# Self-attention that takes x already transposed from the host, in place of transposing it on TensorE

## The edit

The host also passes x with tokens and features exchanged (`xt`). SyncE loads each group's 128 x 2 x 512 block of it into a tile `xt_in` with two transfers, which takes the place of the tile `x_in`, of the same size. The eight transposes of x per group go from TensorE's order. ScalarE copies the high half from `xt_in`, in the same places of its order, and VectorE subtracts it from `xt_in`. With no transposes in the two banks, the shift of the turn for pair 7 goes. The load of the next group's block waits for the low halves instead of for the transposes. The second load of x, for the residual (`x_res`), stays.

```diff
-    return ab_bank[(3 * p + job + (2 if p == 7 else 0)) % 2]
+    return ab_bank[(3 * p + job) % 2]
 # SyncE
-    sp.dma_start(x_in[:, :, :], x_g[0]).then_inc(x_in_loaded, 16)
+    def load_xt(g):
+        for c in range(KC):
+            sp.dma_start(xt_in[:, c, :].rearrange("p (b t) -> p b t", b=GB), xt_g[g, c]).then_inc(xt_loaded, 16)
+
+    load_xt(0)
...
-    sp.wait_ge(xt_done, 2 * g + 2)
-    sp.dma_start(x_in[:, :, :], x_g[g + 1]).then_inc(x_in_loaded, 16)
+    sp.wait_ge(xt_lo_ready, 2 * g + 2)
+    load_xt(g + 1)
 # TensorE, in pair 6 of a group
-    pe.wait_ge(x_in_loaded, 16 * (g + 2))
-    pe.wait_ge(k_ready, k + 2)
-    transpose_x(0, turn(p, 3))
     transpose_probs(k, 1, head)
     project_out(k, (p - 1) % PAIRS)
-    pe.wait_ge(v_ready, k + 2)
-    transpose_x(1, turn(p, 4))
 # TensorE, before the first group
     pe.wait_ge(const_loaded, 32)
-    pe.wait_ge(x_in_loaded, 16)
-    transpose_x(0, turn(6, 3))
-    transpose_x(1, turn(6, 4))
     pe.wait_ge(w_lo_ready, 1)
 # ScalarE
-    act.wait_ge(xt_done, count)
-    nc.scalar.activation(xt_hi[:, c, :], src[:, 0:T], ACT.Copy).then_inc(xt_hi_ready, 1)
+    nc.scalar.activation(xt_hi[:, c, :], xt_in[:, c, :], ACT.Copy).then_inc(xt_hi_ready, 1)
...
+    act.wait_ge(xt_loaded, 32 * (g + 2))
+    split_x(0)
     keep_pt1(k)
+    split_x(1)
 # VectorE
-    nc.vector.tensor_tensor(xt_lo[:, c, :], src[:, 0:T], f32(xt_hi[:, c, :]), ALU.subtract)
+    nc.vector.tensor_tensor(xt_lo[:, c, :], xt_in[:, c, :], f32(xt_hi[:, c, :]), ALU.subtract)
```

More of the change, by code:

```diff
@@ L73, in refine_root, with self_attention @@
     return last
-def self_attention(nc, x_dram, wq_dram, wkv_dram, wo_dram, bo_dram, ident_dram, out_dram):
+def self_attention(nc, x_dram, xt_dram, wq_dram, wkv_dram, wo_dram, bo_dram, ident_dram, out_dram):
     B, S, D = x_dram.shape
@@ L90, in self_attention @@
     x_g = x_dram.rearrange("(g b) s d -> g s b d", b=GB)
+    xt_g = xt_dram.rearrange("(g b) (c p) t -> g c p b t", b=GB, p=P)
     out_g = out_dram.rearrange("(g b) s d -> g s b d", b=GB)
@@ L107, in self_attention @@
         ident = sb("ident", [P, P])
-        x_in = sb("x_in", [P, GB, D])
+        xt_in = sb("xt_in", [P, KC, T])
         x_res = sb("x_res", [P, GB, D])
@@ L126, in self_attention @@
         y_bank = [bank("y_bank0"), bank("y_bank1")]
-        x_in_loaded, x_res_loaded, stored = sem("x_in_loaded"), sem("x_res_loaded"), sem("stored")
+        xt_loaded, x_res_loaded, stored = sem("xt_loaded"), sem("x_res_loaded"), sem("stored")
         w_loaded = [sem("w_loaded0"), sem("w_loaded1")]
@@ L131, in self_attention @@
         w_hi_ready, w_lo_ready = sem("w_hi_ready"), sem("w_lo_ready")
-        xt_done, q_done, k_done, v_done = sem("xt_done"), sem("q_done"), sem("k_done"), sem("v_done")
+        q_done, k_done, v_done = sem("q_done"), sem("k_done"), sem("v_done")
         s_done, pv_done, wo_done = sem("s_done"), sem("pv_done"), sem("wo_done")
@@ L198, in _ @@
         def _(pe):
[L199 to L202, removed]
             def xt(c, cols=slice(0, T)):
@@ L292, in group @@
                         project_v((p + 1) % 8, turn(p, 2))
-                    if p == 6 and not last_group:
-                        pe.wait_ge(x_in_loaded, 16 * (g + 2))
-                        pe.wait_ge(k_ready, k + 2)
-                        transpose_x(0, turn(p, 3))
                     transpose_probs(k, 1, head)
@@ L325, in _, with split_x @@
         def _(act):
-            def split_x(count, c, src):
-                act.wait_ge(xt_done, count)
-                nc.scalar.activation(xt_hi[:, c, :], src[:, 0:T], ACT.Copy).then_inc(xt_hi_ready, 1)
+            def split_x(c):
+                nc.scalar.activation(xt_hi[:, c, :], xt_in[:, c, :], ACT.Copy).then_inc(xt_hi_ready, 1)
             def keep_v(count, job, src):
@@ L359, in group @@
                     if p == 6 and not last_group:
-                        split_x(2 * g + 3, 0, turn(p, 3))
+                        act.wait_ge(xt_loaded, 32 * (g + 2))
+                        split_x(0)
                     keep_pt1(k)
                     if p == 6 and not last_group:
-                        split_x(2 * g + 4, 1, turn(p, 4))
-            split_x(1, 0, turn(6, 3))
-            split_x(2, 1, turn(6, 4))
+                        split_x(1)
+            act.wait_ge(xt_loaded, 32)
+            split_x(0)
+            split_x(1)
             for i, (_, hi, _) in enumerate(weights):
@@ L375, in _, with split_x @@
         def _(dve):
-            def split_x(count, c, src):
+            def split_x(count, c):
                 dve.wait_ge(xt_hi_ready, count)
-                nc.vector.tensor_tensor(xt_lo[:, c, :], src[:, 0:T], f32(xt_hi[:, c, :]), ALU.subtract).then_inc(xt_lo_ready, 1)
+                nc.vector.tensor_tensor(xt_lo[:, c, :], xt_in[:, c, :], f32(xt_hi[:, c, :]), ALU.subtract).then_inc(xt_lo_ready, 1)
             def keep_q(count, src):
@@ L460, in group @@
                     if p == 6 and not last_group:
[L461 to L465, removed]
+                        split_x(2 * g + 3, 0)
+                        split_x(2 * g + 4, 1)
+            split_x(1, 0)
+            split_x(2, 1)
             for i, (_, hi, lo) in enumerate(weights):
@@ L1591, in _, with decoder_layer @@
                 inverse_root(2 * (G - 1) + j)
-def decoder_layer(nc, x, ctxt, wq, wkv, wo, bo, xwq_t, xwk_t, xwv_t, xwo_t, q_norm, k_norm, gate, up, down, rope, ident, out):
+def decoder_layer(nc, x, xt, ctxt, wq, wkv, wo, bo, xwq_t, xwk_t, xwv_t, xwo_t, q_norm, k_norm, gate, up, down, rope, ident, out):
     x1 = nc.dram_tensor("x1", list(x.shape), F32).ap()
     x2 = nc.dram_tensor("x2", list(x.shape), F32).ap()
-    self_attention(nc, x, wq, wkv, wo, bo, ident, x1)
+    self_attention(nc, x, xt, wq, wkv, wo, bo, ident, x1)
     cross_attention(nc, x1, ctxt, xwq_t, xwk_t, xwv_t, xwo_t, q_norm, k_norm, rope, ident, x2)
@@ L1619 @@
     ins = {
-        "x": x, "ctxt": np.transpose(ctx_1024, (0, 2, 1)), "wq": L0_attn_Wq, "wkv": L0_attn_Wkv, "wo": L0_attn_Wo, "bo": L0_attn_bo,
+        "x": x, "xt": np.transpose(x, (0, 2, 1)), "ctxt": np.transpose(ctx_1024, (0, 2, 1)), "wq": L0_attn_Wq, "wkv": L0_attn_Wkv, "wo": L0_attn_Wo, "bo": L0_attn_bo,
         "xwq_t": np.transpose(L0_xattn_Wq), "xwk_t": np.transpose(L0_xattn_Wk),
```

## The program it belongs to

```python
def self_attn(x, Wq, Wkv, Wo, bo):           # 16 heads of 64
    q = x @ Wq                               # (64,128,256) @ (256,1024)
    k, v = split(x @ Wkv, 2, axis=-1)
    probs = softmax(q_h @ k_h.T * 64 ** -0.5)    # per sequence and head
    return concat_heads(probs @ v_h) @ Wo + bo
x = layernorm(x + self_attn(x, Wq, Wkv, Wo, bo))
x = layernorm(x + cross_attn(x, ctx_1024, ...))  # 16 heads of 16, RMS norm and rope on q and k
x = layernorm(x + ffn(x, ...))                   # SiLU gate, both sides rounded to blocks of fp4
```

## Where the time went without the edit

| what | value |
|---|---|
| time, median of 3 runs | 2790.19 us (2788.53 to 2791.99) |
| the profiled execution | 2791.05 us, span 2788.3 us |
| PE (TensorE matmuls) busy over the span | 2420.6 us, 87% |
| DVE (VectorE) busy | 1838.0 us, 66% |
| ACT (ScalarE) busy | 1357.7 us, 49% |
| POOL (GpSimd) busy | 1208.7 us, 43% |
| last matmul on x of self-attention begins | 1167 us |

### One profiled run, no edit

The page is one execution under the profiler, slowest core; times in us unless marked ns, Lnnn a source line. Parts: engine busy times, 40 slices in busy tenths (PEclk is TensorE's granted clock), DMA queues, the critical chain, the costliest instruction groups (busy, mean ns, idle before and its releaser), DMA issues. The chain is left out here.

```text
span 2788.3 us, 55076 instructions
## 1 busy us (share of the span) xinstructions
PE 2420.6 (87%) x18850; PEld 1987.3 (71%) x18850; DVE 1838.0 (66%) x3427; ACT 1357.7 (49%) x4487; POOL 1208.7 (43%) x2292
## 2 busy tenths in 40 slices
PE   7999999999999999957787778778777399999997
PEld 6888888888888888735565556556555277777776
DVE  4555555555555555547767776776776688888886
ACT  4545554555455545435555555555555233343333
POOL 1223323332333233245555555555553256666665
PEclk9999999999999999978888888888888599999999
DMA  2000000000000000020111111111110111111111
GB/s 87 16 23 23 23 23 23 23 23 23 18 13 23 23 23 23 16 63 27 45 30 34 42 30 38 38 30 41 34 30 20 62 34 45 45 45 45 45 47 32
DMA packets 102112, 92.33 MB, mean 33 GB/s; under 512 B 6960, under 2 KB 101040, under 8 KB 102064
## 3 DMA queue, kind: packets, MB, share of 16 engines
q1 hardware_dynamic: 102064, 91.71, 10.6%
HBM read 66.52 MB, written 25.17 MB: 33 GB/s over the span
## 5 line engine op out<-in xcount | busy, mean ns | idle before, releaser
L501 POOL TENSOR_TENSOR a_probs<-a_probs,a_rsum 128x512 f32<-128x512 f32 x256 | 266.7, 1042 | 790.3 <-DVE a_rsum L398 790.3
L338 ACT ACTIVATE a_probs<-a_s_bank,a_neg_max 128x128 f32<-128x128 f32 x1024 | 360.3, 377 | 321.2 <-DVE a_neg_max L439 321.2
L698 PE MATMUL c_t_bank<-c_ident,c_probs 128*128 128x128 f32 x1024 | 222.5, 356 | 207.3 <-DVE c_pt L882 202.0
L698 PEld LDWEIGHTS c_t_bank<-c_ident,c_probs 128*128 128x128 f32 x1024 | 150.6, 180 | 279.4 <-issue 228.9
L439 DVE TENSOR_REDUCE a_neg_max<-a_s_bank 128x4 f32<-128x512 f32 x256 | 164.7, 685 | 269.0 <-PE a_s_bank L235 269.0
L798 ACT ACTIVATE c_probs<-c_s_bank,c_neg_max 128x128 f32<-128x128 f32 x1024 | 284.8, 382 | 64.9 <-DVE c_neg_max L877 64.9
L338 ACT ACTIVATION_READ_ACCUMULATOR a_probs<-a_s_bank,a_neg_max 128x1 f32 x1024 | 221.0, 216 | 0.0
L38 PE MATMUL a_ab_bank<-a_xt_hi,a_w_hi 128*128 128x512 f32 x512 | 216.7, 423 | 4.9 <-DVE a_w_lo L468 4.9
L877 DVE TENSOR_REDUCE c_neg_max<-c_s_bank 128x4 f32<-128x512 f32 x256 | 158.9, 683 | 73.5 <-PE c_s_bank L688 73.5
L40 PE MATMUL a_ab_bank<-a_xt_hi,a_w_lo 128*128 128x512 f32 x512 | 202.7, 396 | 0.0
L980 POOL TENSOR_TENSOR c_k_rot<-c_qk_cos,c_rms 128x256 f32<-128x256 f32 x64 | 57.5, 899 | 330.4 <-DVE c_q_rot L871 330.4
(11 more groups left out here) (190 smaller groups left out, 6857.9 us busy)
## 6 DMA issues: line engine op xcount, KB each, us to landing
a_x_in<-in_x SPq DMA_DIRECT2D x16, 512.0 KB, 4.4
a_x_res<-in_x SPq DMA_DIRECT2D x16, 512.0 KB, 3.6
x<-a_y SPq DMA_DIRECT2D x16, 512.0 KB, 2.9
c_x_in<-x SPq DMA_DIRECT2D x64, 128.0 KB, 2.1
c_ctxt<-in_ctxt SPq DMA_DIRECT2D x64, 128.0 KB, 2.2
c_x_res<-x SPq DMA_DIRECT2D x64, 128.0 KB, 2.3
x<-c_y SPq DMA_DIRECT2D x32, 256.0 KB, 2.2
f_x_next<-x SPq DMA_DIRECT2D x16, 512.0 KB, 4.1
```

The lines of the kernel that those rows point to most:

```text
L338: last = nc.scalar.activation(probs[:, s, b, :], s_bank[s][:, b * P:(b + 1) * P], ACT.Exp, bias=neg_max[:, s, b:b + 1], accum_out=rsum[:, ...
L501: nc.gpsimd.tensor_tensor(probs[:, s, :, :], probs[:, s, :, :], rsum[:, s, :].unsqueeze(2).to_broadcast([P, GB, P]), ALU.mult).then_inc(no ...
L698: last = nc.tensor.transpose(t_bank[:, i * P:(i + 1) * P], probs[:, t, i, :], ident[:, :])
```

## Measured

The edit hardly moved the run time (-0.42%).

The kernel after takes 2779.11 us (median of 5 runs, 2777.19 to 2780.25) where the kernel before takes 2790.71 us beside it (2788.53 to 2791.99): 11.6 us less, a ratio of 0.9958 with an interval of 0.9943 to 0.9973. On another chip the same kernel took 2775.48 us (4 runs) beside 2787.31 us (25 runs), 11.8 us less, ratio 0.9957 (0.9941 to 0.9974).

The account below looks back on a forecast made before the run. TensorE was taken to bound steady self-attention, the weights the start. 14.6 us from transposes leaving TensorE plus 1 us at the start made 15.6: 2790.2 - 15.6 = 2774.6 us, range 2769 to 2781.

Parts of the forecast that it names:

- The sum for the first stage: Self-attention: two sets of four transposes leave TensorE's order, 0.97 us per group, times fifteen groups, 14.6 us gained.
- the second set: Four transposes of x per group on TensorE, 1097.32 to 1097.85 in the trace, priced at 0.53 us.
- The start: Before the first group: splitting x no longer needs a transfer that transposes awaited until 8.78 us; 1 us gain allowed.
- The weights bound the start: At the kernel's start: the second weight's transfer still lands at about 13.83 us, so weights set the limit.
- The loads in shorter runs: Loads of x in self-attention: same bytes in shorter runs, DMA share 0.06, not on the path.
- The projections of pair 7: Self-attention, each group: data loaded a group ahead, so these should not come to wait for the low halves.
- TensorE's clock in the later stages: Two later stages: mean grant 0.82 instead of 0.84 costs some 29 us, time about 2804 us; given little weight.

## Looking back

### Why the prediction was right, and where its sum was off

- **The main cause: eight transposes of x per group left the order of TensorE, the engine that sets the pace of the first stage.** The forecast was 2774.6 us within 2769 to 2781, faster; measured were 2779.11 us against 2790.71, 11.6 us less. With transposes put back on TensorE alone, turning data that nobody reads, while x still came transposed from the host, the kernel took 2788.66 us against 2775.48 for the changed kernel on the same chip: 13.2 us more. With half of them it took 2781.77, 6.3 more. Loading the transposed x beside the old path, unread, changed nothing (ratio 0.9987 to 1.0006).

- **The sum for the first stage held in total, and partly by luck in its parts.** The prediction took 0.44 and 0.53 us for the two sets of four transposes in a group, each from its start to the start of the next work, times 15 groups: 14.6 us. Cross-attention, the next stage, began 14.5 us earlier (1182.2 for 1196.7). But the second set cost 0.44 us too. Of its 0.53 us 0.09 belongs to the step into the next work, which stays without it: from the last matmul ahead of it to the next scores there were 0.12 + 0.53 us with the set and 0.21 without. Pair 6 of the eight pairs of heads in a group, where the transposes stood, went from 9.68 to 8.81 us. The missing 0.09 us came from pair 7, 8.91 to 8.82, which the prediction did not foresee. That was no work of TensorE's: with the transposes put back pair 7 still took 8.81. In the kernel before VectorE's second subtraction ended at 1099.28 us, after the scores of pair 7 were written (1099.01), and VectorE's reduction of these scores came behind it; in the changed kernel the subtraction is over before the reduction. That this delay is the 0.09 us is read from the order of events and was not tried by itself. Had the price been taken from the recorded duration of one transpose, 272 ns, instead of from the steps, the sum would have been 15 x 8 x 0.272 = 33 us, over twice what came. The Trainium skill's page "TensorE: Matmul & The Clock Gate", Part 4: PE-mode transpose, gives about 275 ns for one of 128 x 128 in bf16 inside a kernel; the float32 transposes of this trace agree with that as a duration (272 ns), but it is no cost in a row of them: four step on in 0.44 us, 0.11 us each.

- **The start gave nothing where 1 us was allowed, and this is the step that failed.** The prediction allowed it because the first transposes had stood still until 8.78 us for a transfer that x no longer needs. x was indeed split 5 us earlier (4.64 us for 9.94), but ScalarE then waited 5.68 us for the first weight: the first projection started at 15.81 us instead of 15.61, and the first copy of v at 27.98 instead of 28.00. The weights bound the start, as the prediction itself had said.

- **The loads in shorter runs did not matter, as was said.** The projections of pair 7, the first to use the next group's x, never waited for its low halves: these were ready 1.02 us ahead in each group.

- **Behind the first stage part of the gain went again, and the prediction gave that too little room.** It named TensorE's clock in the later stages, whose phase against the work shifts, as the way to a slower result, at 29 us if the mean grant fell from 0.84 to 0.82, and gave it little weight. The way was right and the size was not: over 600 us in the middle the mean grant did not fall (0.84 before, 0.85 after), and only the end of cross-attention got longer. Cross-attention took 984.8 and 984.6 us in two profiles of the changed kernel and 981.7 to 983.3 in those of the six other kernels. The same three stretches at its end took 87.43 us at grants of 0.83, 0.81 and 0.60 after, and 85.55 us at 0.88, 0.80 and 0.65 before. When dummy transposes ahead of the first group moved the begin of cross-attention from 1182.2 to 1189.7 or 1197.2 us, with nothing else changed, it took 982.4 and 982.5 us, with the old grants of 0.88, 0.80 and 0.65 at its end. So, as far as eight profiles show, a stage that was not touched got about 2 us longer because it began at another moment.

- **The feed-forward can't be charged to the change.** It took 610.4 us after and 608.3 before, but 606.8 in an execution of the changed kernel on another chip, and between 604.9 and 610.4 over all eight profiles, in none of which it was changed. It moves by more than the 2.1 us without a cause in the kernel.

- **In sum** for the two profiles: -14.5 in self-attention, +1.5 in cross-attention, +2.1 in the feed-forward, -10.9 us of span; the medians of the times give -11.6. The forecast of -15.6 lay 4.0 us beside that: 1 us at the start, the rest, as the profiles have it, behind the first stage. One thing does not add up: with all transposes back the median was 1.35 us above the kernel before on the same chip, although its first stage was 1 us shorter than in the profile of the kernel before; its one profiled execution was the fastest of ten, so which stage that median lost its time in is not known.

### What to carry to other kernels

Price what leaves the pacing engine by the step from one start to the next at that place, not by its recorded duration; take off what the step into the next work costs without it, and look further down for a wait that goes with it. A stage that runs TensorE with gaps at a grant below 1.00 can have a length that depends a little on when it begins, as one stage did here, so a gain in an earlier stage need not arrive whole; with a gain of half a per cent, leave some microseconds for that. Bringing x in the layout that the matmul wants showed no cost on the chip here, where each load landed some 39 us before its first use (1043.0 and 1082.18 us for the last). What the host spends on exchanging tokens and features is outside the measured time.

### What was not expected of the hardware

Cross-attention does not run at one pace: its pairs of sequences come in a pattern of three steps, 29.34, 29.33 and 30.07 us in the kernel before, with the granted clock at 0.83, 0.88 and 0.83, mixtures of the two levels 1.2 and 2.4 GHz, and the pattern repeats over the whole loop and on both chips. What differs between these profiles is where in it the loop starts, and so which step its end falls on. The Trainium skill's page "TensorE: Matmul & The Clock Gate", Part 1: The HAM clock gate, says that the gate's phase is free-running and does not reset when a kernel starts, so that executions of one kernel differ. Here two executions of the changed kernel, on two chips, agreed to 0.2 us in this stage and had the same grants at its end; whether more would show other places was not tried.

ScalarE's copy of 128 x 512 takes 626 ns (median) from SBUF where it took 597 ns from PSUM, and VectorE's subtraction 693 ns against 692; neither difference set TensorE's pace here.

A row of transposes alone kept TensorE's clock up. In the kernel with 128 dummy transposes ahead of the first group they run from 28.2 to 43.5 us, after waits for the weights:

```profile
28.00:31.00 3.00, 2.80 (x15) 2.80 (x16) 0.15 (x1) 0.53 (x1) 0.00 (x0) 0.55 0.00 0
31.00:43.50 12.50, 12.50 (x116) 12.34 (x114) 0.00 (x0) 0.00 (x0) 0.00 (x0) 1.00 0.01 1
```

At the start, at 1.2 GHz, they step on by 0.21 us; then the clock rises to 2.4 GHz and they step on by 0.11 us to the end of the row. So the price of a transpose, too, doubles where the granted clock is low.
